# Graph network on one core: sorted records listed in halves of 256 places for two edge stages, additions first in VectorE's turn, bf16 pieces for the first stage's keys

### What does this kernel compute?

```python
# layer 0: attention over the edges of each dst
scores = jnp.einsum('ehd,ehd->eh', q[src], k[dst]) / sqrt(32)
e = jnp.exp(scores - segment_max(scores, dst)[dst])
out = segment_sum(v[src] * (e / z[dst])[:, :, None], dst)
# layer 1: mean for each of 8 relations, then its weight matrix
msg = x[src] * edge_weight[:, None]
h = segment_sum(msg, edge_type * N + dst) / max(cnt, 1)[:, None]
out = einsum('rnc,rco->no', h.reshape(R, N, C), weight) + x @ root + bias
# layer 2: weighted sum
agg = segment_sum(edge_vals[:, None] * x[edge_src], edge_dst)
# layer 3: e = exp(-leaky_relu(s[src] + t[dst])); the sum runs over src
h_prime = segment_sum(e[:, None] * h[dst], src) / rowsum[:, None]
```

### What was edited?

1. The sort also lists, for each run of 256 places by destination that holds edges, its tile and its place (half_tile, half_at). The relation and the weighted-sum stage go through these 220 halves, 110 groups of two, in place of 124 groups of 512. SyncE reads the place of each half into a register and loads the half's records with a transfer of its own: 220 transfers, ahead of the mixer's weights, where there were 4.
2. In all three of these edge stages the additions of the last group stand first in VectorE's turn, and the tile numbers are read into registers ahead of the drain. Where two sums fit in one PSUM bank (width 256) both lie in one and are waited for together; the attention by source has width 257.
3. In the weighted-sum stage VectorE makes bf16 one-hots and ScalarE weighs them.
4. In the first edge stage the transposed one-hots, the keys (as three bf16 pieces, split in the stage of tables) and the maxima are bf16, and the two comparisons of digits are one. The third piece of the keys lies in a buffer of its own.

```diff
@@ -32,6 +32,9 @@
 NG = E // GE + NT
 NG += -NG % 4
 NU = NG * GT
+HALF = GE // 2
+HALVES = E // HALF + NT
+HALVES += -HALVES % 2
 SRC_GRAIN = 256
 SU = (E // SRC_GRAIN + NT) * (SRC_GRAIN // 128)
 SU += -SU % GT
...
         self.beside = None
+
+
+class Halves:
+
+
+    def __init__(self, R):
+        self.rec, self.words, self.loc = R.rec_dst, REC, R_LOC
+        self.units, self.grain = HALVES * HALF // 128, HALF
+        self.tile_of, self.at = R.half_tile, R.half_at
 
 
 class Beside:
...
@@ -448,6 +477,23 @@
                 dve.scalar_tensor_tensor(out=b.sloti[:, :], in0=slot[:, :], scalar=float(b.units), in1=unit[:, :],
                                          op0=ALU.mult, op1=ALU.add)
                 dve.drain().then_inc(b.slotted, 1)
+                if b.halves is not None:
+
+                    tiles_of, places = b.halves
+                    dve.memset(moved[:, 0, :], 0.0)
+                    dve.tensor_copy(moved[:, 1, :], gid[:, 0:HALVES])
+                    dve.drain()
+                    for tile in range(NT - 1):
+                        past = half[:, 1, tile:tile + 1]
+                        dve.tensor_scalar(moved[:, 2, :], gid[:, 0:HALVES], past, half[:, 2, tile:tile + 1],
+                                          ALU.is_ge, ALU.mult)
+                        dve.scalar_tensor_tensor(out=moved[:, 0, :], in0=gid[:, 0:HALVES], scalar=past, in1=moved[:, 0, :],
+                                                 op0=ALU.is_ge, op1=ALU.add)
+                        dve.drain()
+                        dve.tensor_tensor(moved[:, 1, :], moved[:, 1, :], moved[:, 2, :], ALU.add)
+                        dve.drain()
+                    dve.tensor_copy(tiles_of[:, :], moved[:, 0, :])
+                    dve.tensor_copy(places[:, :], moved[:, 1, :])
 
 
...
 
 def advance(program):
@@ -1366,8 +1413,23 @@
     each = b.grain // 128
     sums = GT // each
     wide = table.shape[1]
-    PART = -(-groups // PARTS)
+    halves = isinstance(b, Halves)
+    PART = RUN if halves else -(-groups // PARTS)
+    parts = -(-groups // PART)
+
+    def part_in(c):
+
+        return rec_in[c], 16 * sums * len(range(c * PART, min(groups, (c + 1) * PART))) if halves else 16
+
     turns, adds, ahead = 1, 2, 5
+    paired = sums * width <= 512
+
+    def sum_of(x):
+
+        if paired:
+            return pa[x // sums % adds][:, x % sums * width:(x % sums + 1) * width]
+        return pa[x % adds][:, 0:width]
+
     with ExitStack() as ctx:
         def sem(n):
             return nc.alloc_semaphore(f"{name}_{n}")
...
@@ -1406,20 +1468,27 @@
 
         @block.sync
         def _(sp):
-            view = b.rec[0:b.units * 128, :].rearrange("(p u) r -> p u r", p=128)
-            for c in range(PARTS):
+            view = b.rec[0:(NU if halves else b.units) * 128, :].rearrange("(p u) r -> p u r", p=128)
+            if halves:
+                at_reg = sp.alloc_register(f"{name}_at")
+                for x in range(groups * sums):
+                    sp.reg_load(at_reg, b.at[0:1, x:x + 1])
+                    of = sp.snap(at_reg, min_val=0, max_val=NG * GE // HALF - 1)
+                    sp.dma_start(rc[:, x * each:(x + 1) * each, :], view[:, ds(of * each, each), :])\
+                        .then_inc(rec_in[x // sums // PART], 16)
+            for c in range(0 if halves else parts):
                 at = slice(c * PART * GT, min(b.units, (c + 1) * PART * GT))
                 sp.dma_start(rc[:, at, :], view[:, at, :]).then_inc(rec_in[c], 16)
             if side is not None:
                 side.sync(sp)
-            for c in range(PARTS):
-                sp.wait_ge(rec_in[c], 16)
+            for c in range(parts):
+                sp.wait_ge(*part_in(c))
 
         @block.gpsimd
         def _(pool):
             for g in range(groups):
                 if g % PART == 0:
-                    pool.wait_ge(rec_in[g // PART], 16)
+                    pool.wait_ge(*part_in(g // PART))
                 if g >= GOTS:
                     pool.wait_ge(summed, (g - GOTS + 1) * sums)
                 for j in range(GT):
@@ -1432,8 +1501,11 @@
             own = side.scalar(act) if side is not None else None
             for n in range(-3, groups):
                 g = n + 1
-                if spreads and 0 <= g < groups:
-                    act.wait_ge(logit, g + 1)
+                if 0 <= g < groups:
+                    if spreads:
+                        act.wait_ge(logit, g + 1)
+                    else:
+                        act.wait_ge(placed, g + 1)
                     weights = coef
                     if mode == "gat":
                         act.activation(expd[:, g % 4, :], coef[:, g % 4, :], ACT.Exp, scale=-1.0)
@@ -1442,7 +1514,9 @@
                     if g >= 3:
                         act.wait_ge(summed, (g - 2) * sums)
                     for j in range(GT):
-                        act.activation(placew[:, g % 3, j, :], place[:, g % ahead, j, :], ACT.Copy, scale=weights[:, g % 4, j:j + 1])
+                        u = g * GT + j
+                        weight = weights[:, g % 4, j:j + 1] if spreads else rcf[:, u, R_W:R_W + 1]
+                        act.activation(placew[:, g % 3, j, :], place[:, g % ahead, j, :], ACT.Copy, scale=weight)
                     act.drain().then_inc(weighed, 1)
                 g = n + 3
                 if spreads and g < groups:
@@ -1456,7 +1530,7 @@
 
         @block.tensor
         def _(pe):
-            tile_reg = pe.alloc_register(f"{name}_pe_tile")
+            tile_regs = [pe.alloc_register(f"{name}_pe_tile{k}") for k in range(sums)]
             own = side.tensor(pe) if side is not None else None
             for n in range(-3, groups):
                 g = n + 3
@@ -1467,15 +1541,22 @@
                     for j in range(GT):
                         last = pe.transpose(pt[g % turns][:, j * 128:(j + 1) * 128], place[:, g % ahead, j, :], identb[:, :])
                     last.then_inc(turned, 1)
+                if spreads and 0 <= n + 2 < groups:
+                    for k in range(sums):
+                        x = (n + 2) * sums + k
+                        pe.reg_load(tile_regs[k], b.tile_of[0:1, x:x + 1])
                 g = n
                 if g >= 0:
                     pe.wait_ge(weighed, g + 1)
                     pe.wait_ge(*fetched(g))
                     for j in range(GT):
                         x = (g * GT + j) // each
-                        if j % each == 0 and x >= adds:
+                        if paired:
+                            if j == 0 and g >= adds:
+                                pe.wait_ge(added, (g - adds + 1) * sums)
+                        elif j % each == 0 and x >= adds:
                             pe.wait_ge(added, x - adds + 1)
-                        last = pe.matmul(pa[x % adds][:, 0:width], placew[:, g % 3, j, :], got[:, g % GOTS, j, 0:width],
+                        last = pe.matmul(sum_of(x), placew[:, g % 3, j, :], got[:, g % GOTS, j, 0:width],
                                          start=(j % each == 0), stop=(j % each == each - 1))
                         if j % each == each - 1:
...
@@ -1488,9 +1569,7 @@
                         pe.wait_ge(logit, g - turns + 1)
                     for j in range(GT):
                         if j % each == 0:
-                            unit = (g * GT + j) // each
-                            pe.reg_load(tile_reg, b.tile_of[0:1, unit:unit + 1])
-                            at = pe.snap(tile_reg, min_val=0, max_val=NT - 1)
+                            at = pe.snap(tile_regs[j // each], min_val=0, max_val=NT - 1)
                         last = pe.matmul(pq[g % turns][:, j, 0:3 * sw], placet[:, g % 4, j, :],
                                          pieces[:, ds(at, 1), :, :].rearrange("p a n e -> p (a n e)"), start=True, stop=True)
...
@@ -1520,19 +1599,17 @@
             def ready(g):
 
                 if g % PART == 0:
-                    dve.wait_ge(rec_in[g // PART], 16)
+                    dve.wait_ge(*part_in(g // PART))
 
             for n in range(1 - ahead, groups + 1):
-                g = n + 2
-                if mode == "weight" and 0 <= g < groups:
-                    ready(g)
-                    if g >= 3:
-                        dve.wait_ge(summed, (g - 2) * sums)
-                    for j in range(GT):
-                        u = g * GT + j
-                        dve.tensor_scalar(placew[:, g % 3, j, :], R.iota[:, 0:P], rcf[:, u, b.loc:b.loc + 1],
-                                          rcf[:, u, R_W:R_W + 1], ALU.is_equal, ALU.mult)
-                    dve.drain().then_inc(weighed, 1)
+                g = n - 1
+                if g >= 0:
+                    for x in range(g * sums, (g + 1) * sums):
+                        to = dve.snap(tile_regs[x % sums], min_val=0, max_val=NT - 1)
+                        dve.wait_ge(summed, (g + 1) * sums if paired else x + 1)
```

(104 more changed lines are left out.)

### What did one profiled run look like?

One profiled execution on the slowest core, in us unless ns is written; L12 is line 12 of the kernel. 1 busy time (PEld: TensorE's weight loads), 2 busy tenths in 40 slices (PEclk: granted clock), 3 DMA queues, 4 the chain that ended last, 5 costly groups with the idle time before them and its releaser, 6 DMA issues. The chain is left out here.

```text
span 7334.2 us, 70922 instructions
## 1 busy us (share of the span) xinstructions
PE 4368.4 (60%) x17811; PEld 3099.0 (42%) x17812; DVE 3470.6 (47%) x8561; ACT 1886.0 (26%) x4934; POOL 3004.9 (41%) x3029
## 2 busy tenths in 40 slices
PE   0022677878786593666654843554449954776428
PEld 0000455555554483334443642343238853444315
DVE  6800487777777413436553034632351115553461
ACT  0000166666665121023342110000012211443201
POOL 0677033333332265036662734666104433665200
PEclk9985788898888697888876876777759986998759
DMA  1001133333333374233334322334315642332200
GB/s 38 3 17 27 33 88 93 90 91 91 90 91 66 97 217 114 94 124 90 91 90 57 103 58 88 92 93 90 37 45 169 193 126 75 86 88 74 32 21 17
DMA packets 361225, 601.64 MB, mean 82 GB/s; under 512 B 119031, under 2 KB 245096, under 8 KB 357376
## 3 DMA queue, kind: packets, MB, share of 16 engines
q0 software_dynamic: 162496, 359.47, 20.8%
q1 hardware_dynamic: 198386, 238.43, 10.1%
HBM read 518.82 MB, written 78.64 MB: 81 GB/s over the span
## 5 line engine op out<-in xcount | busy, mean ns | idle before, releaser
L1668 POOL DMA_INDIRECT g0e_got<-g_table,g0e_rc x496 | 476.5, 961 | 1114.5 <-DVEq L1826 840.1
L1426 POOL DMA_INDIRECT g1e_got<-g_table,g1e_rc x496 | 493.3, 995 | 525.2 <-DMA g1e_rc<-rec_dst 296.0
L1426 POOL DMA_INDIRECT g2e_got<-g_table,g2e_rc x496 | 475.4, 959 | 343.2 <-issue 141.5
L1426 POOL DMA_INDIRECT g3e_got<-g_table,g3e_rc x440 | 435.0, 989 | 379.4 <-PE g3e_pa L1478 152.1
L1478 PE MATMUL g2e_pa<-g2e_got,g2e_placew 128*125 128x256 f32 x992 | 330.3, 493 | 389.3 <-DVEq L1579 199.7
L258 POOL DMA_INDIRECT rec_dst<-bydst_rc,bydst_sloti x391 | 402.9, 1031 | 296.0 <-DVEq L450 175.4
L2620 PE MATMUL f_p<-f_w2s,f_hid 128*128 128x256 f32 (+1 forms) x2176 | 498.5, 386 | 42.6 <-ACT f_hid L2640 34.2
L1705 ACT ACTIVATE g0e_spaced<-g0e_spread 125x512 bf16<-125x512 f32 x992 | 499.6, 627 | 27.5 <-PE g0e_spread L1754 15.5
L2609 PE MATMUL f_p<-f_xt,f_w1s 128*128 128x256 f32 (+1 forms) x2176 | 493.4, 384 | 17.8 <-ACT f_hid L2640 6.1
L1754 PE MATMUL g0e_spread<-g0e_expanded,g0e_by_tile 128*125 128x512 bf16 x992 | 410.1, 496 | 106.6 <-ACT g0e_spaced L1705 81.9
L2640 ACT ACTIVATE f_hid<-f_p,f_b1s 128x256 f32<-128x256 f32 (+1 forms) x544 | 250.5, 471 | 856.6 <-PE f_p L2609 502.9
(11 more groups left out here) (653 smaller groups left out, 8271.9 us busy)
## 6 DMA issues: line engine op xcount, KB each, us to landing
f_w1s<-in_L_ffn_W SPq DMA_DIRECT2D x32, 1024.0 KB
f_w2s<-in_L_ffn_W SPq DMA_DIRECT2D x32, 1024.0 KB
g_table<-g1t_out SPq DMA_DIRECT2D x25, 1000.0 KB
f_w1s<-in_L_ffn_w SPq DMA_DIRECT2D x40, 512.0 KB
f_w2s<-in_L_ffn_w SPq DMA_DIRECT2D x40, 512.0 KB
f_results<-f_y SPq DMA_DIRECT2D x72, 256.0 KB
f_b2s<-in_L_ffn_b SPq DMA_DIRECT2D x80, 128.0 KB
f_rows<-XN SPq DMA_DIRECT2D x3, 3125.0 KB
```

The source lines that it names most:

```text
L1426: pool.indirect_dma_start(got[:, g % GOTS, j, :], None, table, bass.IndirectOffsetOnAxis(rc[:, g * GT + j, idx:idx + 1], 0))\
L1668: pool.indirect_dma_start(got[:, s, j, :], None, table, bass.IndirectOffsetOnAxis(rc[:, sl, j, R_IDX:R_IDX + 1], 0)).then_inc(got_in[s], 16)
```

### How fast was the old version?

| | |
|---|---|
| median of 3 runs | 7336.59 us (7334.68 to 7338.28) |
| profiled execution | 7335.94 us, span 7334.2 us |
| TensorE matmul busy | 4368.4 us (60%) |
| VectorE busy | 3470.6 us (47%) |
| GpSimd busy | 3004.9 us (41%) |
| ScalarE busy | 1886.0 us (26%) |
| mean granted TensorE clock | 0.812 |

### What was predicted before the run?

GpSimd's gathers, waiting for buffers the sums free, were taken to pace the three later edge stages, VectorE the first. Terms -10 -70 -35 +35 = -80 us gave 7257 us, range 7140 to 7380 us.

### Did it help?

Run time went up by 2.9%.

The changed kernel took 7548.18 us (median of 8 runs, 7543.22 to 7558.93) where the kernel before took 7335.63 us (8 runs): a ratio of 1.0294, 95% interval 1.0283 to 1.0306. It is slower by 213 us. The prediction was 7257 us, faster by 80 us. The profiled execution has a span of 7551.2 us, 217.0 us more than before.

A forecast was written before the change was run, and what follows sets the result against it.

The forecast's parts named there:

- the mixer's weights behind 220 small transfers: Relation and weighted-sum stages: 220 transfers at 0.8 us, 176 us in all; VectorE waits, some 130 us of each stage lost.
- the gain that was to pay for this wait: Relation and weighted-sum gathers: 110 groups at 5.4 and 5.2 us, 595 and 570 us for 722 and 707, 130 us less each.
- the floor, 1.24 us a gather: Edge stages behind the first: one gather with its issue takes about 1.24 us, so four give 5.0 us a group.
- the key split and the list of halves: Ahead of the first edge stage: five more VectorE operations for each of 25 tiles and the sort's second list, +35 us together.
- Its additions no longer stand behind the logits: Attention by source, 110 groups kept: from 6.6 to about 5.9 us a group, -70 us.
- Cheaper key products and one comparison of digits less: First edge stage, VectorE setting the turn: with shorter waits, about 0.3 us less a turn, -35 us.
- strongest way to a slower kernel: Halved stages: 1.1 us a record transfer, pitch stays 5.7 us, about 7400 us; slower by over 0.2% had chance 0.21.
- 127 and 137 us won against 130 us lost: Relation and weighted-sum stages: fewer, shorter groups against the wait for the mixer's weights, near zero, -10 us together.

### Why was the prediction wrong?

- **The main cause of the slower kernel: the mixer's weights behind 220 small transfers, seen but priced too low.** SyncE now issues 220 record transfers ahead of the mixer's weights in each of two stages. The prediction saw the wait that comes of it and priced it at 130 us a stage, from 0.8 us a transfer. The queue took 0.95 and 0.98 us for each, 209 and 215 us in all, and VectorE stood for 184 and 198 us. With nothing changed but that the weights are asked for after the first 20 transfers, the gathers of the two stages took 157 and 161 us less, and the kernel went from a ratio of 1.0294 to the kernel before to one of 0.9847, 328 us. Without this wait the change would have been faster by 1.5%.
- **The step that failed: the gain that was to pay for this wait was not there.** The prediction said that gathers wait for buffers freed by the sums, so that a leaner turn would bring a group from 5.8 and 5.7 us to 5.4 and 5.2 us. With groups of 512 and the new order of additions a group took 5.90 and 5.72 us; with halves and the weights early 6.05 and 5.80 us; with eight buffers in place of six the gathers of a stage were shorter by 13.6 and 2.9 us only. What halving gives is 14 groups fewer in each stage, at a pace slightly slower than the old one, measured as 138 us for both stages together, where the prediction counted 264 us. What sets the pace stays open. The traffic between the first and the last gather is 91 to 93 GB/s in both stages, before the change, with groups of 512 and the new order, and with halves and the weights early; but it falls to 6 GB/s in a pause of GpSimd, so that a limit of the traffic is not shown.
- **Idle time was counted as a wait for buffers without a row that said so.** In 300 us of the weighted-sum stage before the change GpSimd's idle time was 60.2 us of issue, 3.5 us that ended with the sums, and 36.7 us under a label that no buffer explains (a scatter of records, of which GpSimd issues none in that stretch). The prediction took the first for the floor, 1.24 us a gather, and the rest for waits that leaner turns would remove, though the sums ended only 3.5 us of it. That was the sign that something else ended those waits. The price of a group is what a run of groups takes, 5.8 us, and the burden of proof lies with whoever wants it lower.
- **The start of the program was mis-sized by a factor of three.** The prediction gave the key split and the list of halves 35 us together; 108.5 us were measured. The five operations that it added for each of 25 tiles, at its 0.3 to 0.4 us, are already 38 to 50 us before the list is counted. The key split had 34 us of the loss (products of the keys 59.8 us where they took 25.6 us). The list's 32 us of work stand beside the scatter, where VectorE took 0.70 us for each instruction, whatever its work; the first table's products, 467 to 698 us before, fell to 739 to 796 us, behind the scatter. With the list ahead of the scatter the first edge stage begins 24 us earlier, the time falls by 34 us, and VectorE's idle time between its sorting operations is gone. The Trainium skill, in "Runtime: NRT & Kernel Launch", section Instruction fetch mechanics, says that most engines hold 512 instructions and TensorE 2048, refilled in blocks of 256 over a DMA queue that the engine's sequencer drives itself, and that the cost of a refill is mostly hidden. If this supply is what is slow beside the scatter, it is not hidden here, where steps of an operation of 0.45 us and a drain take 1.40 us. That the scatter slows the supply is argued from this, and no run shows it by itself.
- **The attention by source came out in size.** Its additions no longer stand behind the logits, for which the prediction counted 70 us. Between first and last gathers 56 us were won, and 15 us more up to the end of the program; with only these additions put back the kernel took 59 us more, and 36 of the 56 us were gone. The other 20 us come from something else that was left in. Waits of the gathers that ended with the sums had been 152.1 us there, and were 48.2 us after. So the mechanism that failed in the other two stages held in the one where the profile named those waits.
- **The first edge stage went the right way, at half the size.** Cheaper key products and one comparison of digits less were to give 35 us, and 16 us were won. TensorE's busy time fell by 112 us (1166.6 to 1054.7), and VectorE's by 9 us of 1150. That VectorE sets the turn there, so that work taken from TensorE gives next to nothing, fits this; no run takes the parts of this change by themselves.
- **The path to the other side was the right one, with too low a price.** The prediction's strongest way to a slower kernel was 1.1 us a transfer and groups that stay at 5.7 us, with about 7400 us. The transfers came half of the way (0.95 to 0.98 us), the groups all of it (5.8 to 6.05 us). By its own numbers this way costs 132 us for the transfers and 88 us for the groups beyond the forecast, which makes some 7480 us. And where it set 127 and 137 us won against 130 us lost in each stage, the two stages come to -4 us, not to -10 us.
- **The sum itself holds with the measured terms.** The queue adds 72 us to the forecast of 7257 us, the pace of the groups 138 us, the start 74 us and the first edge stage 19 us. That is some 7560 us, where 7548 us were measured. So the miss lies in the sizes of these four terms, and the largest is the pace of the groups.

### What carries over to other kernels?

A queue is an order: before many small transfers are put into it, look at what stands behind them and who waits for that. Here an edit of three lines that moves ten loads of one mixer and four of the other ahead of 200 transfers is worth 4.5% of the kernel. Before a gain is counted from a shorter wait, name the row that says what ends the wait; where the label is implausible, price the stage by its measured pace. And instructions added beside a long run of small scattered writes can cost more than their busy time: 32 us of them put off the products of the keys by 68 us, and by 44 us when they stood ahead of it.

### What did the runs show of the hardware that was not expected?

- While GpSimd scatters 391 times 128 records of 32 bytes (207 to some 730 us), VectorE takes 0.70 us for each instruction after some 30 us of short list operations: an operation of 0.45 us and a drain in 1.40 us, four operations and two drains in 4.20 us. Before the change it did not, through the whole sort by source. TensorE needs 11.2 us for a tile of the table beside the scatter, of which 7.4 us are idle, before and after; behind the scatter 25 tiles take 57 us in place of 231 us.
- Gathers of 128 rows of 1 KB go out at one per 1.25 us, with pauses between groups of four: in the relation stage mostly after eight or twelve gathers and some 2 us long, in the weighted sum mostly after twelve or sixteen and some 2.5 us, with six buffers and with eight. In one such pause of 3.2 us the traffic falls from 87 to 6 GB/s. Each stage comes to 5.7 to 6.05 us for four gathers.
- A record transfer of 64 bytes for each of 128 partitions lands 1.7 us after its issue and is issued in 0.33 us, and yet the queue takes 0.95 us for each with its register load.
